# Attention layer with a gated output and an expert layer: the first head and the first group's values by plain products instead of fast-matrix (seven-product) blocks

**Trace summary.** The page is one execution under the profiler, slowest core; times in us unless marked ns, Lnnn a source line. Parts: engine busy times, 40 slices in busy tenths (PEclk is TensorE's granted clock), DMA queues, the critical chain, the costliest instruction groups (busy, mean ns, idle before and its releaser), DMA issues.

```text
span 1054.6 us, 15829 instructions
## 1 busy us (share of the span) xinstructions
PE 1014.6 (96%) x5690; PEld 884.8 (84%) x5690; DVE 790.9 (75%) x1095; ACT 667.7 (63%) x1092; POOL 376.3 (36%) x347
## 2 busy tenths in 40 slices
PE   6889999999999999999999999999999999998996
PEld 4778898889988898889988898888988898886784
DVE  7467878679767878679767878679767878678767
ACT  5457864778647864777647864777647874766433
POOL 6424414332324414332323414332323414300565
PEclk9889999999999999999999999999999999998998
DMA  4111111112111111112112102112112102111302
GB/s 154 40 53 58 46 33 59 48 39 71 45 49 58 45 32 60 43 43 71 46 46 60 45 29 63 40 46 70 46 40 66 46 26 65 41 45 41 112 1 80
DMA packets 49006, 55.46 MB, mean 53 GB/s; under 512 B 4256, under 2 KB 41504, under 8 KB 48928
## 3 DMA queue, kind: packets, MB, share of 16 engines
q1 hardware_dynamic: 48928, 54.44, 16.4%
HBM read 52.33 MB, written 2.10 MB: 52 GB/s over the span
## 4 chain that ended last, share of the span: by engine, by line
PE 85%; DVE 9%; issue 2%; POOL 2%; ACT 1%; DMA 0%; SPq 0%; POOLq 0%; DVEq 0%; ACTq 0%
PE ps L1484 20%; PE ps L1485 19%; PE ps L1486 19%; PE ps L1478 8%; PE ps L1479 7%; PE ps L1480 7%; PE ps L1602 1%; PE ps L1587 1%; DVE s L849 1%; DVE wl L868 1%; DVE wl L849 1%; DVE xl L849 1%; DVE yl L849 1%; PE ps L1604 1%; PE ps L1589 1%
## 5 line engine op out<-in xcount | busy, mean ns | idle before, releaser
L1484 PE MATMUL ps<-xh,wh 128*128 128x512 f32 x672 | 270.4, 402 | 12.6 <-DVE wl L849 8.6
L1485 PE MATMUL ps<-xl,wh 128*128 128x512 f32 x672 | 265.1, 395 | 0.0
L1486 PE MATMUL ps<-xh,wl 128*128 128x512 f32 x672 | 264.1, 393 | 0.0
L1399 POOL TENSOR_TENSOR stage<-stage 128x512 f32<-128x512 f32 x64 | 93.1, 1455 | 344.2 <-DMA stage<-stream 344.2
L1419 POOL TENSOR_TENSOR sqacc<-sqacc,sq 128x512 f32<-128x512 f32 x64 | 92.4, 1444 | 289.2 <-ACT sq L503 289.2
L849 DVE TENSOR_TENSOR wl<-stage,wh 128x768 fp32r<-128x768 f32 (+3 forms) x149 | 165.9, 1123 | 37.0 <-ACT wh L350 37.0
L1484 PEld LDWEIGHTS ps<-xh,wh 128*128 128x128 f32 x672 | 127.7, 190 | 39.6 <-issue 9.9
L350 ACT ACTIVATE wh<-stage 128x768 fp32r<-128x768 f32 (+3 forms) x149 | 125.5, 855 | 53.6 <-PE ps L1480 33.7
L1486 PEld LDWEIGHTS ps<-xh,wl 128*128 128x128 f32 x672 | 127.7, 190 | 27.8
L1485 PEld LDWEIGHTS ps<-xl,wh 128*128 128x128 f32 x672 | 128.2, 191 | 23.0
L1484 PE MATMUL ps<-wh,xh 128*128 128x256 f32 x448 | 129.4, 289 | 5.2 <-DVE wl L849 5.2
(11 more groups left out here) (142 smaller groups left out, 2189.4 us busy)
## 6 DMA issues: line engine op xcount, KB each, us to landing
stage<-stream SPq DMA_DIRECT2D x64, 384.0 KB, 3.3
stage<-stream SPq DMA_DIRECT2D x36, 256.0 KB, 2.8
stage<-stream SPq DMA_DIRECT2D x66, 128.0 KB, 2.1
dec<-decay SPq DMA_DIRECT2D x32, 128.0 KB, 2.0
acc<-xt SPq DMA_DIRECT2D x4, 512.0 KB, 5.9
stage<-x SPq DMA_DIRECT2D x8, 256.0 KB, 4.2
out<-acc SPq DMA_DIRECT2D x8, 256.0 KB, 2.0
stg<-lora_router SPq DMA_DIRECT2D x1, 288.0 KB, 3.0
```

The costliest lines, as they stand in the source:

```text
L1399: nc.gpsimd.tensor_tensor(stage[:, s, 1:5:3, :], stage[:, s, 0:6:5, :], stage[:, s, 7:8, :].broadcast_to([P, 2, U]), ALU.add).then_inc(t_p ...
L1484: nc.tensor.matmul(dst, wt[0], mv_[0], start=start, stop=False, skip_group_check=True)
L1485: nc.tensor.matmul(dst, wt[0], mv_[1], start=False, stop=False, skip_group_check=True)
L1486: return nc.tensor.matmul(dst, wt[1], mv_[0], start=False, stop=stop, skip_group_check=True)
```

**Old kernel.**

- median of three runs: 1056.68 us (1054.97 to 1058.63)
- profiled execution: 1056.38 us, span 1054.6 us
- TensorE busy: 1014.6 us, 96% of the span
- VectorE, ScalarE, GpSimd busy: 790.9, 667.7, 376.3 us
- TensorE busy from 260 to 388 us: 127.85 of 128 us
- first group: first product of QK0: 8.86 us
- first product of V0: 32.39 us
- scores of half the first head: 52.10 to 53.24 us
- first product of G01, first product of QK1: 62.85 us, 73.77 us
- high part of a piece of 128x512, ScalarE: 0.58 to 0.61 us
- silu of 128x512 from PSUM, ScalarE: 0.60 us
- granted clock from 60 to 70 us, from 70 to 80 us: 0.66, 1.00

**Task.**

```python
qkv = silu(x @ qkv_w.T)                      # per head: q, k, v
# linear attention with decay, block by block, over each batch of the sequence
scores = einsum('bhnd,bhmd->bhnm', cq, ck) * diag_decay
intra  = einsum('bhnm,bhmd->bhnd', scores, cv)
inter  = einsum('bhnd,bhde->bhne', cq * q_decay, kv)
xf     = attn * rsqrt(mean(attn * attn) + EPS)
gate   = sigmoid(x @ gate_w.T)
x      = layernorm(x + (gate * norm_w * xf) @ out_w.T)
x      = layernorm(x + ffn(x))               # base product, 8 experts of rank 16, router
```

**Change tried.** The first group's QK0, V0 and V1 are no longer seven-product blocks. q and k of the first head are made by eight plain half products (`plain`), the values of four heads by eight plain token tiles of 12 matmuls of 512 columns each (`first_value`). x comes in eight loads of 256 KB, the first weights in two loads; both are split in that grain. The four sums of x that the seven-product blocks need are made after that, by VectorE alone (GpSimd made two of them). The weights for the plain products need no sums, so GpSimd starts with those of G01. G01 is now the first seven-product block. The blocks are counted from G01 on (`block_no`, `place_of`, `group_of`), and the warm-up has 6 matmuls instead of 10. The groups after the first keep their order.

```diff
-WARMUP = 10
+WARMUP = 6
...
+            sp.dma_start(stage[:, 0, 0:2, :], stream[0, :, 0:2, :]).then_inc(w_in[0], 16)
+            x_load(0)
+            x_load(1)
+            sp.dma_start(stage[:, 0, 2:4, :], stream[0, :, 2:4, :]).then_inc(w_in[1], 16)
+            for i in range(2, 8):
+                x_load(i)
+            rows_load(1)
...
 # ScalarE
+            def first_group():
+                first_weights(0)
+                x_piece(xh[:, 0, half(0)], 0)
+                x_piece(xh[:, 0, half(1)], 1)
+                first_weights(1)
+                x_piece(xh[:, 1, half(0)], 2)
...
+                rows_hi(1, SLOT["first_a"], 0)
+                rows_hi(1, SLOT["first_a"] + 2, 1)
+                act.wait_ge(d_done, 1)
+                silu(qh[:, half(0)], ps[:, B0, :], -1.0).then_inc(q0_hi, 1)
+                silu(first_out, ps[:, B0, :], -1.0).then_inc(d_out, 1)
...
+                first_value(0)
+                x_split(5, 0)
+                x_split(6, 1)
+                first_value(1)
+                x_split(7, 2)
+                x_split(3, 3)
+                first_value(2)
+                first_value(3)
+                sums_hi(0, "g01", "A")
+                first_value(4)
+                scores_hi(0, 0)
+                first_value(5)
+                first_value(6)
+                scores_hi(0, 1)
+                first_value(7)
+                sums_hi(0, "g01", "B")
+                values_hi(0)
...
 # VectorE
+            def x_sums():
+                a11, a12, a21, a22 = (quad[:, i, :] for i in range(4))
+                nc.vector.tensor_tensor(y[:, 0, :], a21, a22, ALU.subtract).then_inc(x_sum, 1)
+                dve.wait_ge(x_sum, 1)
+                nc.vector.tensor_tensor(y[:, 1, :], a11, y[:, 0, :], ALU.subtract).then_inc(x_sum, 1)
+                nc.vector.tensor_tensor(y[:, 2, :], a21, a11, ALU.subtract).then_inc(x_sum, 1)
+                dve.wait_ge(x_sum, 2)
+                nc.vector.tensor_tensor(y[:, 3, :], a12, y[:, 1, :], ALU.subtract).then_inc(x_sum, 1)
...
 # GpSimd
-            sums(0, "qk0")
...
-            sums(0, "va")
-            sums(0, "vb")
             nc.gpsimd.memset(sqacc[:, :, :], 0.0).then_inc(sqacc_zero, 1)
-            pool.wait_ge(x_lo, 7)
+            sums(0, "g01")
+            pool.wait_ge(x_lo, 12)
...
 # TensorE
+            def first_value(t):
...
+                pe.wait_ge(d_out, t + 1)
+                for k in range(KT):
+                    if t == 0:
+                        pe.wait_ge(t_lo, 3 + k)
...
+                    last = mm3(ps[:, t % 4, :], (hi[:, xs], lo[:, xs]), (wh[:, slot:slot + 2, :], wl[:, slot:slot + 2, :]),
+                               k == 0, k == KT - 1)
+                last.then_inc(d_done, 1)
+
+            def first_group():
...
+                plain(1, *x1, 0, B0, True, False, first=True)
+                plain(1, *x1, 1, B1, True, False)
+                pe.wait_ge(t_lo, 2)
+                plain(3, *x2, 2, B0, False, True).then_inc(d_done, 1)
+                plain(3, *x2, 3, B1, False, True).then_inc(d_done, 1)
+                plain(5, x8h, x8l, 0, B2, True, False)
+                plain(5, x8h, x8l, 1, B5, True, False)
+                plain(7, *x4, 2, B2, False, True).then_inc(d_done, 1)
+                plain(7, *x4, 3, B5, False, True).then_inc(d_done, 1)
+                for t in range(4):
+                    first_value(t)
+                scores(0, 0)
+                first_value(4)
+                first_value(5)
+                scores(0, 1)
+                first_value(6)
+                first_value(7)
...
             for g in range(GROUPS):
-                n, h = NB * g, HG * g
-                qk0(g)
-                v0(g)
-                v1(g)
-                if g > 0:
+                h = HG * g
+                if g == 0:
+                    first_group()
+                else:
+                    qk0(g)
+                    v0(g)
+                    v1(g)
                     output(g)
                 g01(g)
```

More of the change, by code:

```diff
@@ L65, in load_no, with block_no, place_of, group_of @@
     return len(LOADS0) + (g - 1) * len(LOADS) + LOADS.index(name)
+def block_no(g, place):
+    return NB * g + place - G01
+def place_of(n):
+    return (n + G01) % NB
+def group_of(n):
+    return (n + G01) // NB
 def heads_before(n):
-    return HG * (n // NB) + sum(b < n % NB for b in (QK0, QK1, QK2, QK3))
+    return HG * group_of(n) + sum(b < place_of(n) for b in (QK0, QK1, QK2, QK3))
 def build(nc, stream, xt, x, decay, norm_w, base_b, lora_router, router_b, expert_map, ident_in, ones_in, fresh_in, out):
@@ L144, in build @@
         bch_l = flat(vl[:, :, :])[:, 0:W]
+        x8h, x8l = flat(vh[:, :, :]), flat(vl[:, :, :])
+        w0h = yh[:, :, :, :].rearrange("p s a n -> p (s a n)").rearrange("p (u n) -> p u n", n=U)
+        w0l = yl[:, :, :, :].rearrange("p s a n -> p (s a n)").rearrange("p (u n) -> p u n", n=U)
         ps = ctx.enter_context(nc.psum_tensor("ps", [P, 8, W], FP32))
         B0, B1, B2, B5, S_B = 0, 1, 2, 3, 4
-        x_in = [sem(f"x_in{i}") for i in range(4)]
+        x_in = [sem(f"x_in{i}") for i in range(8)]
+        w_in = [sem(f"w_in{i}") for i in range(2)]
         res_in = [sem(f"res_in{t}") for t in range(TT)]
-        zeros_set, x_hi, x_lo, x_sum, x7_sum, x3_sum = (sem("zeros_set"), sem("x_hi"), sem("x_lo"), sem("x_sum"),
-                                                       sem("x7_sum"), sem("x3_sum"))
-        b11_hi, b11_lo = sem("b11_hi"), sem("b11_lo")
+        zeros_set, x_hi, x_lo, x_sum = sem("zeros_set"), sem("x_hi"), sem("x_lo"), sem("x_sum")
+        d_done, d_out = sem("d_done"), sem("d_out")
         t_in = [sem(f"t_in{i}") for i in range(2)]
@@ L242, in wait_free @@
                     eng.wait_ge(p_done[3], n + V1 + 1)
-                elif name == "g01":
+                elif name == "g01" and g > 0:
                     eng.wait_ge(p_done[4], n + V1 + 1)
@@ L258, in wait_free @@
                     eng.wait_ge(p_done[7], n - NB + QK2 + 1)
-                elif name == "va" and g > 0:
+                elif name == "va":
                     eng.wait_ge(p_done[7], n - NB + QK3 + 1)
@@ L262, in wait_free @@
                     eng.wait_ge(p_done[7], n + QK0 + 1)
+                elif name == "g01" and g == 0:
+                    eng.wait_ge(d_done, 12)
                 elif name == "g23":
@@ L298, in next_group, with x_load @@
                     rows_load(TAIL_LOAD + ["qk0", "va", "vb"].index(name))
[L300 to L303, removed]
+            def x_load(i):
+                sp.dma_start(quad[:, i // 2, half(i % 2)], xt[i // 2, :, half(i % 2)]).then_inc(x_in[i], 16)
+            sp.dma_start(stage[:, 0, 0:2, :], stream[0, :, 0:2, :]).then_inc(w_in[0], 16)
[5 more added lines that the diff above has]
+            rows_load(1)
             load_decay(0)
@@ L378, in u2_copy @@
                 act.wait_ge(c12_added, n)
+                if n == 0:
+                    act.wait_ge(d_out, 10)
                 copy(ps[:, B1, :], ps[:, B0, :]).then_inc(cp01, 1)
@@ L460, in gate_head @@
             def gate_head(n):
-                return 0 if n % NB == G01 else 2
+                return 0 if place_of(n) == G01 else 2
             def g11_out(n):
                 act.wait_ge(p_done[2], n + 1)
-                act.wait_ge(y_lo, TT * (n // NB))
+                act.wait_ge(y_lo, TT * group_of(n))
                 tanh(y[:, gate_head(n), half(0)], ps[:, B0, :], -0.5).then_inc(c11_out, 1)
@@ new lines, in x_piece, with x_split, first_weights @@
+            def x_piece(dst, i):
+                act.wait_ge(x_in[i], 16)
+                copy(dst, quad[:, i // 2, half(i % 2)], scale=-1.0).then_inc(x_hi, 1)
+            def x_split(i, place):
+                act.wait_ge(x_sum, place + 1)
+                copy(xh[:, i - 1, :], y[:, place, :]).then_inc(x_hi, 1)
+            def first_weights(e):
+                act.wait_ge(w_in[e], 16)
+                copy(w0h[:, 2 * e:2 * e + 2, :], stage[:, 0, 2 * e:2 * e + 2, :]).then_inc(t_hi, 1)
+            def first_value(t):
+                act.wait_ge(d_done, 5 + t)
+                silu(v[:, t, :], ps[:, t % 4, :], -1.0).then_inc(d_out, 1)
@@ L649, in g01 @@
             def g01(g):
-                n = NB * g + G01
+                n = block_no(g, G01)
                 sums_hi(g, "qk1", "A")
@@ L662, in qk1 @@
             def qk1(g):
-                n, h = NB * g + QK1, HG * g
+                n, h = block_no(g, QK1), HG * g
                 u2_copy(n)
@@ L943, in gated @@
                 dve.wait_ge(sq_done, 2 * h + e + 1)
-                n = NB * (h // HG) + (G01 if h % HG < 2 else G23)
+                n = block_no(h // HG, G01 if h % HG < 2 else G23)
                 if e == 0 and h % HG % 2 == 0:
@@ new lines, in x_sum_low, with first_weights, first_low @@
+            def x_sum_low(i, place):
+                dve.wait_ge(x_hi, 9 + place)
```

(136 more changed lines are left out.)

206 lines of the change are left out of this document (82 added, 124 removed).

**Outcome.** Run time went down by 1.7%.

The changed kernel takes 1037.56 us (median of 4 runs, 1037.11 to 1039.91) against 1056.63 us before (4 runs): 19.1 us less, ratio 0.9833 with a 95% interval of 0.9816 to 0.9851. The profiled execution took 1037.39 us with a span of 1035.6 us, against 1054.6 us.

A forecast was written before the change was run, and what follows sets the result against it. TensorE was taken to bound the kernel, so the first group's gain reaches the end whole: QK1 at 54.6 us instead of 73.77 us, 19.2 us earlier, gives 1038 us, with a range of 1033.5 to 1044 us.

The forecast's parts named there:

- What bounds the kernel: Whole kernel: TensorE is busy without a gap past the first group, so time saved there reaches the end whole.
- Waits against work: First group: three more products, 3 to 4 us more work, against 13.7 us of waits and matmuls at 0.43 us.
- What held the old first group: First group: products waited three times for low parts, 13.7 us; after the change none waits for sums of x or weights.
- The start and the plain products: Kernel start: first matmul at about 6.3 us, 18 plain matmuls at 0.43 us and 30 at 0.23 us, to 20.9 us.
- Sums of x out of the way: Behind the values: eight operations of 1024 columns, about 1.2 us each, fit even if GpSimd slows some to 2.2 us.
- The step that missed: G01 to QK1: G01 starts at 45.0 us, 8.2 us of products plus 1.4 us, QK1 at 54.6 us.
- The way to the other side: Values: slow pace throughout, 96 times 0.2 us or 19 us; with another stall near 1059 us; chance of slower 0.015.

**Why the prediction was right.**

The change saves 17.8 us ahead of the first attention product (60.07 us against 77.85 us) because TensorE hardly waits for operands in the first group any more: its waits after the first product fall from 14.9 to 3.7 us, and with them most of the time lost to the slow matmuls behind them (9.9 to 3.9 us). The forecast was 1038 us with a range of 1033.5 to 1044 us; 1037.56 us was measured, against 1056.63 us before.

- **What bounds the kernel.** The forecast said that a gain in the first group reaches the end whole, since TensorE is busy afterwards. It does: 975.5 us pass from the first attention product to the end, 976.8 us before.
- **Waits against work.** It set three more products of work (3 to 4 us) against the waits and the slow matmuls behind them. In the traces 3.1 us of work is added, 11.2 us of waits, 6.0 us of slow pace and 3.7 us of start go. The slow pace is no second gain that stands for itself: with idle products filling the waits of the old kernel, so that its matmuls stayed at 0.23 us, the first attention product moved only from 77.85 to 75.03 us (1053.59 us in all, against 1055.69 us), as the products then waited for their operands.
- **What held the old first group.** It named the sums of x and of weights. Two runs of the old kernel bear that out in part. With GpSimd's sums for V0 and V1 and its two differences of x cut to 8 columns, 2.8 us were saved at the first attention product; with the splits of V0's weights put ahead of the copies and evictions of q and k as well, another 5.4 us, 1046.62 us in all. So 8.2 of the 17.8 us were the late start of V0 (32.39 us, then 26.67 us) and the slow matmuls after it. Two things made it late, one behind the other: GpSimd's sums, for which ScalarE waited until 28.8 us, and splits that stood in ScalarE's and VectorE's order behind work that V0 didn't need. The new order with whole sums was not run. ScalarE's and VectorE's splits after those sums take 1.4 us in the old kernel's trace, so V0 could start at about 30.2 us, some 2 us earlier, an estimate. The remaining 9.6 us went only with the rest of the change: plain products that start on the first pieces of x, no copy between banks, no weight sums ahead, and G01's weights split before the last values. The last of these is worth 1.7 us: with that split put behind the values in the changed kernel, G01 waited 3.50 us and the first attention product came at 61.75 us (1040.82 us in all). How much of the rest is the price of the seven products, and how much their order in the old kernel, stays open.
- **The start and the plain products.** It took 6.3 us for the first matmul, 18 slow matmuls and 20.9 us for the values' start. The first product stood at 5.18 us, the second waited until 6.91 us for the next piece of x, 14 were slow, and the values started at 20.38 us. Its first product was 1.1 us too late and four slow matmuls too many, the second wait was missing, and together that is 0.5 us: the errors cancelled, by luck. The eight small loads, which make the early first product, hardly count: with x in four loads the first product stood at 6.99 us, the values started at 20.87 us, and the kernel took 1037.71 us.
- **Sums of x out of the way.** It gave VectorE eight operations of 1.2 us behind the values' start. They ran from 22.38 to 31.66 us, with none slowed, while TensorE first needed them at 45.9 us. Put ahead of the value weights, they made the values wait 2.3 us and cost 4.0 us at the first attention product (1042.45 us).
- **The step that missed.** One wait of 1.4 us was allowed in G01; it measured 1.08 us. QK1 was to follow at 54.6 us, 19.2 us earlier than before, and started at 55.87 us, 17.9 us earlier. A second wait of 1.64 us had not been counted. ScalarE's timeline of the changed kernel shows it:

```profile
50.19 0.58 ACT L371 ACTIVATE ps<-ps 128x512 f32<-128x512 f32 x1 [0.29 <-PE ps L1561]
54.40 0.84 ACT L371 ACTIVATE wh<-stage 128x768 fp32r<-128x768 f32 x1 [3.62 <-POOL stage L1489]
55.15 0.58 ACT L483 ACTIVATE y<-ps 128x512 f32<-128x512 f32 x1
```

The tanh that empties G01's bank stands in ScalarE's order behind the split of G23's weights, whose sums GpSimd finished at 54.4 us, after a load that had to wait for G01's own weights to be split. Before, the same tanh was done at 72.8 us, ahead of QK1 at 73.77 us, because TensorE was slower to get there: from the last low part of G01's weights to the end of this tanh it is 8.8 us before and 8.2 us after, while the twelve slow matmuls in front of QK1 are gone. This is a part of the gain turned into a new wait. The total was met all the same, since the rest from the first attention product on was 1.2 us shorter in this profile, which is no more than its scatter and so luck.

- **The way to the other side.** The forecast's rival was a slow pace all through the values. It did not come: from 12.6 us on the matmuls of 512 columns ran at 0.23 us up to QK1, but for the first one after a wait or after scores (0.28 to 0.33 us). The Trainium skill, TensorE: Matmul & The Clock Gate, section "Wait — 56ns, not 53.3ns?", states 426.7 ns from start to start for 512 columns at 1.2 GHz and 215.7 ns at 2.4 GHz. The slow stretches agree with 0.43 us; the fast ones are 0.2275 us here, and the measured value decides.

**What to carry to other kernels.**

In a start-up stretch, write down what each first product needs and in which order each helper engine makes it: a form with fewer products (21 against 24 here), ordered as it was, can lose to the plain one while operands arrive, because it wants sums and copies first. Before a form is changed, look for a split that stands in an in-order queue behind an eviction it has nothing to do with: moving three of them gave 5.4 us here with the form kept, in a kernel whose sums had been cut so that they came early. With the sums still late it would have been some 2 us, by the estimate above. When TensorE gets there 18 us sooner, go through the next block's queues again, as a wait that was covered shows itself (1.64 us).

**What the runs showed of the hardware.**

**A wait and the clock.** The length of a wait did not settle whether slow matmuls follow. After 2.32 us (sums of x early) the first matmul was slow at once; after 2.94 us (the old kernel with its sums cut and V0's splits ahead) the first two ran fast and the next ones slow; after 2.70 us in the same kernel all were fast; after 3.50 us (G01's weights late) four ran fast before the pace fell to 0.43 us. Another 2.94 us, in the old kernel with its sums cut alone, made 14 matmuls slow from the first on. So the loss behind a wait of 2 to 4 us was 0 to 2.9 us here, and a sum should carry it as a range. The granted clock shows the lower level, 1.2 GHz, in the later slow stretches (0.50 from 62.8 to 68.5 us in the kernel before, 0.53 from 22.7 to 26.1 us with the sums of x early). In the first ones it reads 1.00 (from 5.2 to 12.6 us in the changed kernel, from 16.4 to 20.7 us in the kernel before), though most starts are 0.43 us apart there too, so that there the pace alone tells.

**GpSimd beside VectorE.** Four low parts of 1024 columns took 8.94 us while GpSimd added, 4.62 us in the changed kernel without it:

```profile
27.04 4.62 DVE L907 TENSOR_TENSOR xl<-y,xh 128x1024 fp32r<-128x1024 f32 x4
```

The Trainium skill, SBUF — State Buffer, section "SBUF: two separate sides", says that a VectorE operation with two inputs in SBUF and a GpSimd operation that reads SBUF shut each other out of a shared port for a whole instruction. The trace agrees in that both are longer: VectorE by 4.3 us, and GpSimd's first sum of a block took 2.26 us in that stretch against 1.27 us at 34.85 us in the same kernel, beside an idle VectorE.
